# Feed-forward tail of an eight-core Trainium2 kernel: a PSUM bank for each down product, and TensorE's, ScalarE's and VectorE's tail written in another order

## The chip, the cores and the metric

The kernel runs on all 8 NeuronCores of one Trainium2 chip (trn2), four on each of its two dies. Each pair of cores computes one of four sequences: both cores of a pair do the whole sequence up to the keys and values of the attention, and each does its own half of the queries behind that. The cores do not talk to each other. The metric is the device time in microseconds of the slowest core; the time before is the median of 3 runs.

## The reference

The state is `x`, 4 sequences of 512 tokens by 512 channels. A layer is added to it four times, each one behind a "mix" of `x` with a side input (`cond` below):

```python
x = x + _L0_attn_ref(_L0_cond_ref(x, f, f, ...), ...)
x = x + _L0_ffn_ref(_L0_cond2_ref(x, f, f, ...), L0_ffn_w1, L0_ffn_w2)
x = x + _L1_attn_ref(_L1_cond_ref(x, f, f, ...), Wq, Wk, Wv, Wo)
x = x + _L1_ffn_ref(_L1_cond2_ref(x, f, f, ...), W, ln_w, ln_b)
```

The feed-forward layer that the change touches is the second of them:

```python
def bitlinear158(x, w):
    xn = simple_rms_norm(x)
    xq = ste(xn, activation_quant(xn))      # 8 bits for each token
    wq = ste(w, weight_quant(w))            # -1, 0 or 1
    return jnp.einsum('bsi,oi->bso', xq, wq)
h = jax.nn.gelu(bitlinear158(x, w1), approximate=False)     # 512 -> 2048
h = jax.nn.gelu(h, approximate=False)
return bitlinear158(h, w2)                                  # 2048 -> 512
```

A mix is a scan over the tokens forward and one backward, of `exp(f)` and of `exp(f)*f`, whose quotient is multiplied by `sigmoid(x)`. All of a mix but the sigmoid depends on the side input alone, so it can be computed ahead of `x`:

```python
num = nf + nb - ekv + euk * vf
den = df + db - ek + euk
base = jax.nn.sigmoid(r.astype(jnp.float32)) * (num / jnp.maximum(den, 1e-08))
```

## The kernel before

One program, written by hand for each engine, with semaphores for all waits. Each phase is a block; at its end stands a barrier over all engines (its branch is L1282 for the feed-forward phase). Order within an engine is the order of the code. `x` lies channels on partitions: 4 tiles of 128 channels by 512 tokens. Phases are the mamba layer, the feed-forward layer `ffn0_phase`, the attention `attn_phase`, and the last layer `ffn1_phase`.

`ffn0_phase` works on four tiles of 128 tokens, `t` = 0 to 3. For each tile:

- `up(t)` on TensorE: four groups of four products (L1368) into one of three banks `m1_ps`; ScalarE's `first(t)` reads each group with a gelu (L1452), then does the second gelu (L1456) and the sum of squares (L1460) on the whole row of 2048.
- VectorE's `second(t)`: the largest value (L1558), a chain of small operations on scales, three passes of the row (L1562, L1563, L1567). The last gives the quantised row `hqt`.
- `hidden(t)` on TensorE: 16 transposes of `hqt` into two banks (L1383). ScalarE's `placed(t)` copies both (L1466, two copies) to `hq` for tiles 0 to 2; for tile 3 VectorE does it (L1601, two copies).
- `down(t)` on TensorE: 16 products (L1392) into the one bank `m2_ps`, `fb[3]`. Since all four tiles use this bank, `down(t)` waits until ScalarE's `last(t-1)` has read it (`act_y`, L1390).
- ScalarE's `last(t)`: the product times its scale into `yo` (L1475).
- `out(t)` on TensorE: four transposes of `yo` back to channels (L1400) into the one bank `o_ps`, `fb[4]`; it waits for `last(t)` and for VectorE's `last(t-1)`, which reads the bank.
- VectorE's `last(t)`: adds the bank to `x` (L1572). ScalarE's `sigmoid(t)` (L1504) then makes the gate of the next mix, and VectorE's `gate(t)` (L1579) multiplies it into `cin`, the attention's input.

Beside that the phase computes the next mix (`after`, class `Cond`) in pieces put between the above: clamps and exponentials, products and sums on GpSimd (L165 to L180), four scans for each channel tile on VectorE (L220), the inverse of the denominator on ScalarE as a Ln and an Exp (L149, L152), and VectorE's quotient (L247). The scans of channel tile 3 come last, behind `second(3)`. Ln and Exp live in one table of ScalarE, gelu and sigmoid in two others, so ScalarE's code loads the table for Ln and Exp at L1496 and that for sigmoid at L1498, each by an ACT_TABLE_LOAD.

TensorE's order ahead of the change, from L1407 on:

```python
up(0); up(1); up(2)
hidden(0)
up(3)
hidden(1)
down(0)
hidden(2)
down(1)
out(0)
down(2)
hidden(3)
out(1)
down(3)
out(2)
out(3)
```

The attention begins behind the barrier with products of `cin` and the keys' weights on TensorE (L1742), and with the loads of the rotary table on SyncE's queue and of `wv` and `wo` on ScalarE's.

Of the kernel before, what the change touches and what calls it, by code (L numbers as in the profile page):

```python
# [26 lines left out]
P = 128  # L27
NCORES = 8
S, C = 512, 512
CT = C // P  # L30
# [1248 lines left out]
def ffn0_phase(nc, a, k):  # L1279


    with ExitStack() as c:  # L1282
# [32 lines left out]
        yo = work[:, 16:18, :]  # L1315
        fb = [c.enter_context(nc.psum_tensor(f"f_bank{i}", [P, 512], F32)) for i in range(7)]
        x_ps = [fb[i] for i in (0, 4, 3, 6)]
        m1_ps, m2_ps, o_ps = (fb[1], fb[2], fb[5]), fb[3], fb[4]
        xq_ps = fb[5][:, :].bitcast(BF16)
        hq_ps = [fb[i][:, :].bitcast(BF16) for i in (6, 0)]  # L1320

# [22 lines left out]
        def _(pe):  # L1344
# [29 lines left out]
            def hidden(t):  # L1374

                pe.wait_ge(dv_hq, t + 1)
                for i in range(2):
                    if t:

                        pe.wait_ge(hq_placed, 2 * t + i - 1)  # L1380
                    for j in range(8):
                        n = 8 * i + j
                        mm = nc.tensor.transpose(hq_ps[i][:, j * P:(j + 1) * P], hqt[:, t % 2, n * P:(n + 1) * P], k.identb[:, :])  # L1383
                    mm.then_inc(pe_hq, 1)

            def down(t):

                pe.wait_ge(hq_placed, 2 * t + 2)
                if t:
                    pe.wait_ge(act_y, t)  # L1390
                for i in range(IT):
                    mm = nc.tensor.matmul(m2_ps[:, :], hq[:, t % 2, i, :], w2q[:, i, :], start=(i == 0), stop=(i == IT - 1))  # L1392
                mm.then_inc(pe_m2, 1)

            def out(t):

                pe.wait_ge(act_y, t + 1)
                pe.wait_ge(dv_o, t)
                for j in range(CT):
                    mm = nc.tensor.transpose(o_ps[:, j * P:(j + 1) * P], yo[:, t % 2, j * P:(j + 1) * P], k.ident[:, :])  # L1400
                mm.then_inc(pe_o, 1)


# [12 lines left out]
            up(3)  # L1416
            hidden(1)
            down(0)
            hidden(2)
            down(1)  # L1420
            out(0)
            down(2)
            hidden(3)
            out(1)
# [5 lines left out]
        def _(act):  # L1430
# [31 lines left out]
            def placed(t):  # L1462

                for i in range(2):
                    act.wait_ge(pe_hq, 2 * t + i + 1)
                    nc.scalar.copy(hq[:, t % 2, 8 * i:8 * i + 8, :].rearrange("p j e -> p (j e)"), hq_ps[i][:, :]).then_inc(hq_placed, 1)  # L1466

            def last(t):

                act.wait_ge(pe_m2, t + 1)  # L1470
                act.wait_ge(dv_scale[1], t + 1)
                if t >= 2:

                    act.wait_ge(pe_o, t - 1)
                nc.scalar.activation(yo[:, t % 2, :], m2_ps[:, :], ACT.Copy, scale=sc[:, 1, 8, t:t + 1]).then_inc(act_y, 1)  # L1475

            nc.scalar.preload_act_table_set(EXP_LN)
            some(weights, 1)
# [11 lines left out]
            placed(0)  # L1490
            first(TT - 1)
            placed(1)
            placed(2)
            last(0)
            last(1)
            nc.scalar.preload_act_table_set(EXP_LN)  # L1496
            whole(later)
            nc.scalar.preload_act_table_set("sigmoid_and_others")  # L1498

# [27 lines left out]
        def _(v):  # L1527
# [41 lines left out]
            def last(t):  # L1569

                v.wait_ge(pe_o, t + 1)
                nc.vector.tensor_tensor(k.x[:, :, t * P:(t + 1) * P], k.x[:, :, t * P:(t + 1) * P],  # L1572
                                        o_ps[:, :].rearrange("p (j e) -> p j e", j=CT), ALU.add).then_inc(dv_o, 1)

            def gate(t):

# [18 lines left out]
                second(t)  # L1595
                some(later, DVE_PIECES[t + 1])
            last(0)

            for i in range(2):
                v.wait_ge(pe_hq, 2 * (TT - 1) + i + 1)  # L1600
                nc.vector.tensor_copy(hq[:, (TT - 1) % 2, 8 * i:8 * i + 8, :].rearrange("p j e -> p (j e)"), hq_ps[i][:, :]).then_inc(hq_placed, 1)  # L1601
            whole(later)
            for t in range(1, TT):
                last(t)
                gate(t - 1)
            gate(TT - 1)
            link.close()

# [607 lines left out]
```

## Time and profile before

| | us |
|---|---|
| median of 3 runs | 559.45 (558.19 to 559.76) |
| the profiled execution's own time | 561.77 |
| span of its slowest core (core 3), first to last instruction | 560.0 |
| spans of all eight cores | 559.2, 556.9, 558.6, 560.0, 548.1, 550.6, 548.7, 549.3 |
| TensorE busy, share of the span | 441.3, 79% |
| VectorE busy | 392.9, 70% |
| ScalarE busy | 257.1, 46% |
| GpSimd busy | 224.9, 40% |

The span is the time between a core's first and last instruction; 1.8 us lie around it. Busy times are sums over the whole program. The granted clock of TensorE is given as a share of full speed (2.4 GHz); 0.50 is the lower level, 1.2 GHz. The mean was 0.81 on cores 0 to 3 and 0.85 on cores 4 to 7. The feed-forward phase's tail, which the change is about, lies at 320 to 361.5 us on core 3.

### The profile page before, as it was taken

What the parts mean: (1) busy time and instruction counts of PE and PEld (TensorE: products, weight loads), DVE (VectorE), ACT (ScalarE), POOL (GpSimd) and SP (SyncE); (2) the same over time, 40 slices, a digit from 0 to 9 for tenths busy, and PEclk for the clock granted to TensorE, in tenths of its full rate; (3) what the DMA queues carried; (4) which work ended last, traced back from release to release, by engine and by line L of the source; (5) the groups of instructions that cost most, each with busy time, mean ns of one, the idle gap of its engine ahead of it and who ended that gap; (6) DMA issues with size and microseconds to landing.
All of it is one profiled execution on the core that took longest, in us unless ns stands there. A gap on an engine that the chain in (4) does not pass through costs nothing. (4 is left out here: it accounts for less than half of the span.)

```text
span 560.0 us, 7251 instructions; the slowest of 8 cores (548.1 to 560.0 us)
## 1 busy us (share of the span) xinstructions
PE 441.3 (79%) x2630; PEld 245.4 (44%) x2630; DVE 392.9 (70%) x639; ACT 257.1 (46%) x442; POOL 224.9 (40%) x214
## 2 busy tenths in 40 slices
PE   0269998779788888997374748799996789999977
PEld 0023433244456556342221423344784355565655
DVE  5997799746697898488789998303406786668643
ACT  4424623660545566373779946211113434544521
POOL 5773645627354576635042341001214643333300
PEclk9997998959755555887567667678997889999999
DMA  7990002000940000800760000096033100000001
GB/s 205 322 235 10 2 15 28 0 0 1 278 156 2 22 2 2 298 2 0 225 225 0 3 0 1 7 325 195 1 76 97 54 0 2 1 1 1 2 1 37
DMA packets 11944, 39.67 MB, mean 71 GB/s; under 512 B 4164, under 2 KB 6596, under 8 KB 10244
## 3 DMA queue, kind: packets, MB, share of 16 engines
q1 hardware_dynamic: 11620, 33.96, 20.8%
q10 hardware_dynamic: 288, 5.24, 2.7%
q8 instruction: 21, 0.34, 0.2%
q14 instruction: 15, 0.12, 0.1%
HBM read 35.33 MB, written 0.72 MB: 64 GB/s over the span
## 5 line engine op out<-in xcount | busy, mean ns | idle before, releaser
L570 PE MATMUL m_bank<-cin,big 128*128 128x512 f32 (+1 forms) x88 | 45.4, 661 | 24.3 <-DVE cin L247 24.3
L1912 POOL TENSOR_SCALAR work<-work,a_total 128x128 f32<-128x128 f32 (+3 forms) x64 | 36.0, 565 | 64.1 <-DVE a_total L1961 64.1
L1877 ACT ACTIVATE work<-a_bank,a_nmax 128x128 f32<-128x128 f32 (+3 forms) x64 | 33.7, 527 | 56.7 <-DVE a_nmax L1956 56.1
L1956 DVE TENSOR_REDUCE a_nmax<-a_bank 128x1 f32<-128x128 f32 (+3 forms) x64 | 30.9, 484 | 19.3 <-PE a_bank L1773 19.1
L898 ACT ACTIVATE m_late<-m_bank 128x512 f32<-128x512 f32 x32 | 18.9, 594 | 52.0 <-PE m_bank L671 52.0
L220 DVE TENSOR_TENSOR_SCAN work<-dve_bank,edges,work 128x512 f32<-128x512 f32 x32 | 39.8, 1273 | 0.6
L570 PEld LDWEIGHTS m_bank<-cin,big 128*128 128x128 f32 (+1 forms) x88 | 17.1, 204 | 51.0 <-issue 44.0
L220 DVE TENSOR_TENSOR_SCAN work<-dve_bank,work 128x512 f32<-128x512 f32 x32 | 37.7, 1206 | 0.9 <-POOL work L165 0.9
L1771 PE MATMUL a_bank<-a_keys,a_q 64*128 64x128 f32 (+3 forms) x128 | 28.1, 518 | 10.4 <-ACT work L1877 10.3
L1368 PE MATMUL f_bank<-big,f_xq 128*128 128x512 bf16 x64 | 23.2, 536 | 14.7 <-ACT f_h L1452 11.5
L570 PE MATMUL m_diag<-cin,big 128*128 128x512 f32 x64 | 31.1, 626 | 4.0 <-ACT m_y L833 4.0
L1815 PE MATMUL a_bank<-a_q,big 128*128 128x256 f32 x128 | 33.4, 388 | 0.2 <-ACT a_q L1865 0.2
L1901 POOL TENSOR_TENSOR work<-work,a_rope 128x512 f32<-128x512 f32 x8 | 12.7, 1616 | 50.7 <-DMA work<-work 27.7
L742 PE MATMUL m_diag<-m_late,m_xeo 64*32 64x64 f32 x1024 | 21.6, 307 | 11.6 <-DVE m_late L1146 6.0
L1786 PE MATMUL a_bank<-ident,work 128*128 128x128 f32 x160 | 27.9, 283 | 2.7 <-DVE work L1970 2.7
L1970 DVE COPY work<-a_bank 128x128 f32<-128x128 f32 (+3 forms) x48 | 22.9, 477 | 7.9 <-PE a_bank L1786 7.8
L1749 PE MATMUL a_bank<-big,wq 128*128 128x256 f32 x128 | 28.2, 382 | 0.0
L1749 PEld LDWEIGHTS a_bank<-big,wq 128*128 128x128 f32 x128 | 24.6, 192 | 4.0 <-issue 0.6
L742 PEld LDWEIGHTS m_diag<-m_late,m_xeo 64*32 64x32 f32 x1024 | 14.3, 153 | 25.1 <-issue 25.0
L1392 PE MATMUL f_bank<-big,f_hq 128*128 128x512 bf16 x64 | 21.4, 508 | 4.8 <-ACT work L1475 4.8
L695 PEld LDWEIGHTS m_bank<-m_xc,work 128*128 128x128 f32 x112 | 24.8, 323 | 0.8 <-issue 0.2
L695 PE MATMUL m_bank<-m_xc,work 128*128 128x64 f32 x112 | 24.2, 407 | 0.0
(309 smaller groups left out, 1061.8 us busy)
## 6 DMA issues: line engine op xcount, KB each, us to landing
big<-in_w1T SPq DMA_DIRECT2D x1, 4096.0 KB, 19.5
work<-in_w2T SPq DMA_DIRECT2D x2, 2048.0 KB, 9.4
wq<-in_wq SPq DMA_DIRECT2D x1, 4096.0 KB, 20.5
big<-in_wo ACTq DMA_DIRECT2D x1, 4096.0 KB, 22.5
big<-in_winT SPq DMA_DIRECT2D x1, 2688.0 KB, 17.5
big<-in_winT SPq DMA_DIRECT2D x1, 2048.0 KB, 19.9
m_wout<-in_woutT SPq DMA_DIRECT2D x1, 2048.0 KB
m_y<-in_fT SPq DMA_DIRECT2D x4, 256.0 KB, 4.5
```

What stands on the lines that cost most here:

```text
L220: nc.vector.tensor_tensor_scan(self.pair[:, x, q, way], decay, self.pair[:, x, q, way], begin, ALU.mult, ALU.add).then_inc(self.scanned, 1)
L570: mm = nc.tensor.matmul(out[0:width, :], win[:, i, first:first + width], cin[:, i, :], start=(i == 0), stop=(i == CT - 1))
L695: mm = nc.tensor.matmul(bank[STATE_BANK][:, n * CHUNK:(n + 1) * CHUNK], prev[:, n - 1, m * P:(m + 1) * P], xc[:, 9, n * CHUNK:(n + 1) * CH ...
L742: mm = nc.tensor.matmul(diag[32 * hp:32 * hp + 32, q, t * CHUNK:(t + 1) * CHUNK], xeo[64 * q:64 * q + 64, m % 2, par, t, 32 * hp:32 * hp + ...
L1368: mm = nc.tensor.matmul(m1_ps[n % 3][:, :], xq[:, t, i, :], w1q[:, i, o * 512:(o + 1) * 512], start=(i == 0), stop=(i == CT - 1))
L1749: mm = nc.tensor.matmul(out[:, h * OWN:(h + 1) * OWN], wq[:, i, m * P:(m + 1) * P], cin_own[:, i, :], start=(i == 0), stop=(i == CT - 1))
L1771: nc.tensor.matmul(bank[(n + par) % 3][:, 0:w], q[rows, i, t * P:(t + 1) * P], keys[rows, i // 2, 0:w], start=True, stop=False)
L1786: mm = nc.tensor.transpose(bank[3 + n % 2][:, j * P:(j + 1) * P], probs[:, n % NP_, j * P:(j + 1) * P], k.ident[:, :])
L1815: mm = nc.tensor.matmul(to, wo[:, 2 * i + h, o * P:(o + 1) * P], heads[:, :, h, :], start=False, stop=(i == QD - 1 and h == 1 and o % 2 == 1))
L1877: nc.scalar.activation(probs[:, n % NP_, 0:w], bank[n % 3][:, 0:w], ACT.Exp, bias=nmax[:, n % 8:n % 8 + 1], accum_out=total[:, n % 8:n % 8 ...
L1912: nc.gpsimd.tensor_scalar(probs[:, n % NP_, 0:w], probs[:, n % NP_, 0:w], total[:, n % 8:n % 8 + 1], 1.0, ALU.mult, ALU.mult).then_inc(poo ...
L1956: nc.vector.tensor_reduce(nmax[:, n % 8:n % 8 + 1], bank[n % 3][:, 0:w], AX.X, ALU.max, negate=True).then_inc(dv_max, 1)
```

## The change

- Each down product has a bank: `m2_ps` becomes `(fb[3], fb[1], fb[2], fb[5])`. The last three are the banks of the up products, so `down(t)` for `t` over 0 waits for the end of all first gelus (`act_first`, 16) in place of `act_y`.
- `out(t)` alternates between `fb[4]` and `fb[3]`, and waits for VectorE only from tile 2 on, and then for the tile two back.
- TensorE: `hidden(2)` moves behind `down(1)` and `out(0)`.
- ScalarE: the table for Ln and Exp is loaded behind `placed(1)`; then come `last(0)`, the inverses of the mix for channel tiles 0 to 2, `placed(2)`, `last(1)`, `placed(3)`, the inverse of channel tile 3, and the table for sigmoid.
- VectorE: the two copies of tile 3 are gone (ScalarE does them); `last(1)` moves ahead of the mix's quotients, and each `gate` comes one tile later.

```diff
-        m1_ps, m2_ps, o_ps = (fb[1], fb[2], fb[5]), fb[3], fb[4]
+        m1_ps, m2_ps, o_ps = (fb[1], fb[2], fb[5]), (fb[3], fb[1], fb[2], fb[5]), (fb[4], fb[3])
...
                 pe.wait_ge(hq_placed, 2 * t + 2)
                 if t:
-                    pe.wait_ge(act_y, t)
+
+                    pe.wait_ge(act_first, 4 * TT)
                 for i in range(IT):
-                    mm = nc.tensor.matmul(m2_ps[:, :], hq[:, t % 2, i, :], w2q[:, i, :], start=(i == 0), stop=(i == IT - 1))
+                    mm = nc.tensor.matmul(m2_ps[t][:, :], hq[:, t % 2, i, :], w2q[:, i, :], start=(i == 0), stop=(i == IT - 1))
...
                 pe.wait_ge(act_y, t + 1)
-                pe.wait_ge(dv_o, t)
+                if t >= 2:
+
+                    pe.wait_ge(dv_o, t - 1)
                 for j in range(CT):
-                    mm = nc.tensor.transpose(o_ps[:, j * P:(j + 1) * P], yo[:, t % 2, j * P:(j + 1) * P], k.ident[:, :])
+                    mm = nc.tensor.transpose(o_ps[t % 2][:, j * P:(j + 1) * P], yo[:, t % 2, j * P:(j + 1) * P], k.ident[:, :])
...
             down(0)
-            hidden(2)
             down(1)
             out(0)
+            hidden(2)
             down(2)
...
             placed(1)
+            nc.scalar.preload_act_table_set(EXP_LN)
+            last(0)
+            some(later, 6)
             placed(2)
-            last(0)
             last(1)
-            nc.scalar.preload_act_table_set(EXP_LN)
+            placed(3)
             whole(later)
             nc.scalar.preload_act_table_set("sigmoid_and_others")
...
             last(0)
-
-            for i in range(2):
-                v.wait_ge(pe_hq, 2 * (TT - 1) + i + 1)
-                nc.vector.tensor_copy(hq[:, (TT - 1) % 2, 8 * i:8 * i + 8, :].rearrange("p j e -> p (j e)"), hq_ps[i][:, :]).then_inc(hq_placed, 1)
+            last(1)
             whole(later)
-            for t in range(1, TT):
+            for t in range(2, TT):
                 last(t)
-                gate(t - 1)
+                gate(t - 2)
+            gate(TT - 2)
             gate(TT - 1)
```

How the instructions stand on TensorE, from the end of `hidden(1)`'s neighbour `up(3)` to the end of the phase (L1383 is `hidden`, L1392 and now L1393 `down`, L1400 and now L1403 `out`):

```order
 L1383 MATMUL f_bank<-identb,f_hqt 128x128 x16
-L1392 MATMUL f_bank<-big,f_hq 128x512 x16
+L1393 MATMUL f_bank<-big,f_hq 128x512 x32
+L1403 MATMUL f_bank<-ident,work 128x128 x4
 L1383 MATMUL f_bank<-identb,f_hqt 128x128 x16
-L1392 MATMUL f_bank<-big,f_hq 128x512 x16
-L1400 MATMUL f_bank<-ident,work 128x128 x4
-L1392 MATMUL f_bank<-big,f_hq 128x512 x16
+L1393 MATMUL f_bank<-big,f_hq 128x512 x16
 L1383 MATMUL f_bank<-identb,f_hqt 128x128 x16
```

`down(0)` and `down(1)` now stand in one row of 32, with `out(0)` behind them, and the transposes of tile 2 come behind both.

ScalarE before, from `placed(1)` and `placed(2)` (four copies in one row) to the last sigmoids (L1466 `placed`, L1475 `last`, L149 and L152 the inverse, L1504 the sigmoids):

```order
L1466 COPY f_hq<-f_bank 128x1024 x4
L1475 ACTIVATE work<-f_bank,f_sc 128x512 x2
L1496 ACT_TABLE_LOAD
...
L149 ACTIVATE work<-work 128x512
L152 ACTIVATE work<-work,lngain 128x512
L1498 ACT_TABLE_LOAD
L1475 ACTIVATE work<-f_bank,f_sc 128x512
```

ScalarE now, from the load of the table behind `placed(1)` to `last(2)` (L1469 `placed`, L1478 `last`):

```order
L1496 ACT_TABLE_LOAD
L1478 ACTIVATE work<-f_bank,f_sc 128x512
...
L149 ACTIVATE work<-work 128x512
L152 ACTIVATE work<-work,lngain 128x512
L1469 COPY f_hq<-f_bank 128x1024 x2
L1478 ACTIVATE work<-f_bank,f_sc 128x512
L1469 COPY f_hq<-f_bank 128x1024 x2
L149 ACTIVATE work<-work 128x512
L152 ACTIVATE work<-work,lngain 128x512
L1503 ACT_TABLE_LOAD
L1478 ACTIVATE work<-f_bank,f_sc 128x512
```

Three of the four inverses have moved ahead of `placed(2)`, and one, behind the new `placed(3)`, still stands ahead of the second table load and of `last(2)`.

VectorE from the additions to `x` to the end of the phase (L1572 and now L1577 `last`, L1601 the copies, L247 the quotients, L1579 and now L1584 `gate`):

```order
-L1601 COPY f_hq<-f_bank 128x1024 x2
...
+L1577 TENSOR_TENSOR x<-x,f_bank 128x4x128 x2
 L247 SCALAR_TENSOR_TENSOR mid<-work,cap 128x512 x4
...
+L1577 TENSOR_TENSOR x<-x,f_bank 128x4x128
+L1584 TENSOR_TENSOR cin<-cin,work 128x4x128
+L1577 TENSOR_TENSOR x<-x,f_bank 128x4x128
+L1584 TENSOR_TENSOR cin<-cin,work 128x4x128 x3
```

Behind the last addition to `x` there are now three gates; before there were two.

## Rows read from the trace of the kernel before

**Rows 1.** Spans of the cores: us, mean granted clock of TensorE.

```profile
core 0: 559.2 us, clock 0.812
```

**Rows 2.** Waits on core 3, 325 to 363 us: total, times, longest us.

```profile
ACT work L1475 <- PE f_bank L1392: 12.5, 2, 6.3
```

**Rows 3.** Timeline of TensorE, core 3: start us, us, instructions, idle before them and its releaser.

```profile
318.73 1.23 PE L1368 MATMUL f_bank<-big,f_xq 128*128 128x512 bf16 x4 [1.50 <-ACT f_h L1452]
...
320.83 4.37 PE L1392 MATMUL f_bank<-big,f_hq 128*128 128x512 bf16 x16
331.09 1.89 PE L1383 MATMUL f_bank<-identb,f_hqt 128*128 128x128 bf16 x16 [5.89 <-DVE f_hqt L1567]
334.82 6.01 PE L1392 MATMUL f_bank<-big,f_hq 128*128 128x512 bf16 x16 [1.84 <-ACT work L1475]
...
345.89 1.22 PE L1383 MATMUL f_bank<-identb,f_hqt 128*128 128x128 bf16 x16
...
350.23 6.65 PE L1392 MATMUL f_bank<-big,f_hq 128*128 128x512 bf16 x16 [2.58 <-ACT work L1475]
...
358.27 0.72 PE L1400 MATMUL f_bank<-ident,work 128*128 128x128 f32 x4 [0.87 <-DVE x L1572]
361.57 11.02 PE L1742 MATMUL a_bank<-cin,wk 128*128 128x512 f32 x18 [2.58 <-PEq L1282]
```

**Rows 4.** Timeline of VectorE, core 3.

```profile
329.81 1.23 DVE L1567 TENSOR_SCALAR f_hqt<-f_h 128x2048 bf16<-128x2048 f32 x1
...
337.19 1.23 DVE L1567 TENSOR_SCALAR f_hqt<-f_h 128x2048 bf16<-128x2048 f32 x1
...
343.33 0.66 DVE L1572 TENSOR_TENSOR x<-x,f_bank 128x512 f32<-128x512 f32 x1
...
347.83 2.73 DVE L247 SCALAR_TENSOR_TENSOR mid<-work,cap 128x512 f32<-128x512 f32 x4
...
359.03 0.69 DVE L1572 TENSOR_TENSOR x<-x,f_bank 128x512 f32<-128x512 f32 x1 [0.18 <-PE f_bank L1400]
359.63 1.47 DVE L1579 TENSOR_TENSOR cin<-cin,work 128x512 f32<-128x512 f32 x2
```

**Rows 5.** Timeline of ScalarE, core 3.

```profile
324.56 1.91 ACT L1466 COPY f_hq<-f_bank 128x1024 bf16<-128x1024 bf16 x2
...
333.98 0.70 ACT L1475 ACTIVATE work<-f_bank,f_sc 128x512 f32<-128x512 f32 x1
...
341.57 1.28 ACT L1496 ACT_TABLE_LOAD   x1
342.87 0.63 ACT L149 ACTIVATE work<-work 128x512 f32<-128x512 f32 x1
...
344.16 0.61 ACT L149 ACTIVATE work<-work 128x512 f32<-128x512 f32 x1
...
349.98 0.62 ACT L1504 ACTIVATE work<-x 128x512 f32<-128x512 f32 x1
```

**Rows 6.** Timeline of GpSimd, core 3: the sum that the last inverse reads.

```profile
342.32 1.27 POOL L176 TENSOR_TENSOR work<-work,f_rooms 128x512 f32<-128x512 f32 x1 [10.59 <-DVE work L220]
```

**Rows 7.** Timeline of TensorE, core 4: a pause with the clock kept.

```profile
313.19 1.04 PE L1368 MATMUL f_bank<-big,f_xq 128*128 128x512 bf16 x4 [2.05 <-ACT f_h L1452]
```

**Rows 8.** Timeline of VectorE, core 0.

```profile
341.36 0.66 DVE L1572 TENSOR_TENSOR x<-x,f_bank 128x512 f32<-128x512 f32 x1
...
356.53 1.47 DVE L1579 TENSOR_TENSOR cin<-cin,work 128x512 f32<-128x512 f32 x2
```

**Rows 9.** Timeline of TensorE, core 3, attention, at a clock of 0.81.

```profile
369.80 10.15 PE L1742 MATMUL a_bank<-cin,wk 128*128 128x512 f32 x19
```

**Rows 10.** Windows on core 3: busy us (instructions) of PE, PEld, DVE, ACT, POOL, then clock, DMA share, GB/s.

```profile
350.20:356.80 6.60, 6.58 (x17) 2.43 (x18) 1.56 (x3) 0.40 (x1) 0.00 (x0) 0.53 0.00 0
...
400.00:450.00 50.00, 41.88 (x211) 29.80 (x209) 23.08 (x51) 14.85 (x39) 18.97 (x22) 0.90 0.23 64
450.00:500.00 50.00, 46.88 (x282) 28.96 (x284) 34.81 (x102) 22.81 (x68) 17.03 (x32) 0.97 0.00 1
```

More of the change, by code:

```diff
@@ L1474, in last @@
                     act.wait_ge(pe_o, t - 1)
-                nc.scalar.activation(yo[:, t % 2, :], m2_ps[:, :], ACT.Copy, scale=sc[:, 1, 8, t:t + 1]).then_inc(act_y, 1)
+                nc.scalar.activation(yo[:, t % 2, :], m2_ps[t][:, :], ACT.Copy, scale=sc[:, 1, 8, t:t + 1]).then_inc(act_y, 1)
             nc.scalar.preload_act_table_set(EXP_LN)
@@ L1572, in last @@
                 nc.vector.tensor_tensor(k.x[:, :, t * P:(t + 1) * P], k.x[:, :, t * P:(t + 1) * P],
-                                        o_ps[:, :].rearrange("p (j e) -> p j e", j=CT), ALU.add).then_inc(dv_o, 1)
+                                        o_ps[t % 2][:, :].rearrange("p (j e) -> p j e", j=CT), ALU.add).then_inc(dv_o, 1)
             def gate(t):
```

## The prediction, made before the changed kernel ran

> **What bounds the kernel now.** I read the spans first: core 3 has the longest, 560.0 us, and core 0, with 559.2, is close enough to take its place [rows 1]. The profiled execution took 561.77 us against a median of 559.45, so I work out a difference on its spans and apply it to the median. Cores 0 to 3 set the time; cores 4 to 7 end some 10 us earlier.
>
> Then the waits of the tail [rows 2]: ScalarE stands 12.5 us for down products. TensorE in turn waits 1.84 and 2.58 us for ScalarE's `last` [rows 3]. The timelines show where. `hidden(2)` waits 5.89 us for the quantised row [rows 3], which VectorE ends at 331.04 [rows 4], although `hq` of tile 1 was placed at 326.47 [rows 5] and `down(1)` could have run then. `down(1)` starts at 334.82, 0.84 us after ScalarE's `last(0)` began [rows 3, 5], because the one bank had to be read; `down(3)` waits 2.58 us in the same way, behind a table load and four inverses. The pauses have a second price. `down(0)` took 4.37 us, `down(1)` 6.01 and `down(3)` 6.65 [rows 3], the last with a granted clock of 0.53, near the lower level of 1.2 GHz, which is 0.50 [rows 10]. The phase ends with VectorE's last gate at 361.10 [rows 4], and TensorE starts the attention 0.47 us later [rows 3]. The attention and all its loads are issued behind that barrier, so what the tail gains should move everything behind it.
>
> **What VectorE does not gain.** `second(2)`, `second(3)` and the last scans are one unbroken stretch on VectorE, which ends at 343.33 on core 3 [rows 4]. The change moves nothing in it, and its only waits on TensorE (for `hidden(0)` and `hidden(1)`) stay early. GpSimd's sum, which the last inverse needs, begins at 342.32 and takes 1.27 [rows 6]. So the new tail hangs on 343.33 and 343.59, whatever TensorE does.
>
> **TensorE's new chain, core 3.** `down(1)` starts when tile 1 is placed, 326.6, and takes 4.4 if the clock stays: to 331.0. `out(0)` (0.72 [rows 3]) ends at 331.5; its `last(0)` was done at 328.5 (326.47, a table load to 327.8, 0.7 for the copy [rows 5]). `hidden(2)` finds its row ready (331.04) and ends at 332.6. ScalarE's three inverses take 1.29 each, from one Ln to the next [rows 5], and end at 332.3; they hold `placed(2)` by perhaps 0.3 us. It ends at 334.2. `down(2)`: 334.3 to 338.7. `hidden(3)`: its row is ready at 338.42 [rows 4], so to 339.8, and `out(1)` to 340.3. `placed(3)` on ScalarE: 339.3 to 341.2. `down(3)`: 341.3 to 345.7, against 350.23 to 356.88 before. The moved work costs nothing on the path: the first table load and three inverses lie in ScalarE's former pause, and the two copies that ScalarE takes from VectorE last 1.9 us as on the other tiles. Without that cover the 5.2 us of load and inverses would come onto the path to `down(2)`.
>
> **The clock.** Pauses in this chain are 1.4 (ahead of `down(1)`), 1.7 (ahead of `down(2)`) and 1.0 us (ahead of `down(3)`). A pause of 1.50 left four products at 1.23 us on core 3 [rows 3], and one of 2.05 left four at 1.04 on core 4 [rows 7]; the one of 2.58 was followed by the lower level [rows 3, 10]. I take the high speed for all three products. The other bound: all at the lower level at first, `down(1)` at 6.01, the others at 6.65, the transposes at 1.89 instead of 1.22 [rows 3].
>
> **The new end, core 3.** ScalarE is now last. Ln of tile 3 at 343.6, Exp and table load: `last(2)` at 346.3 (1.4 and 1.3 [rows 5]). `out(2)` follows 0.84 after it, at 347.1. `last(3)` comes behind `sigmoid(0)`, at 347.5 (`last` and sigmoid follow each other at 0.6 [rows 5]); `down(3)`, done at 345.7, has 1.8 us of slack there. `out(3)` at 348.3, the last addition to `x` 0.76 later (358.27 to 359.03 [rows 3, 4]), at 349.1. Behind it stand three gates instead of two. Two end 2.07 us after that addition's start [rows 4], three 2.8: the reordering of the gates costs 0.7. VectorE is free for all this, since the quotients (2.73 [rows 4]) run from 344.7 to 347.4. End 351.9, against 361.10: a gain of **9.2 us**.
>
> **The sum.** On core 0 the scans end at 341.36 and the gates at 358.00 [rows 8]. With the same 8.55 us between both as on core 3, the new end is 349.9, a gain of 8.1. The new spans are 550.8 on core 3 and 559.2 - 8.1 = 551.1 on core 0, which now sets the time: 8.9 less than 560.0. At the entry of the attention TensorE's pause grows by 0.7, from 2.58. The first 18 products there took 11.02 us; at 0.534 each [rows 9] they would be 9.6, so 1.4 us were already lost to the lower level [rows 3]. A longer pause can cost between nothing and another 1.4; I take 0.4, nearer the row, since a pause of 2.58 already brings most of it. Net 8.5: 559.45 - 8.5 = **551.0 us**. The worse bound of the clock: `down(3)` ends at 352.5, `out(3)` at 354.2, the gates at 357.1, a gain of 4.0 and a time of 555.4. The better bound, 549.3, is no extra loss at the entry and the lowest run of before, 558.19 - 8.9.
>
> **A table load's price.** On ScalarE the load at 341.57 is followed by the Ln at 342.87, 1.30 us later [rows 5]; the sum uses that. The Trainium skill (ScalarE: Activation LUTs, "What ACT_TABLE_LOAD costs") gives some 1.28 us for the load and about 1.38 more for a drain, 2.66 for every switch. By that rule the sigmoid's load, which here stands on the path, would put 1.4 us more on the end and the time would be 552.4. The trace does not agree with the page here: no such gap stands in that row.
>
> **Rivals.**
> 1. *The clock falls in the tail after all* (for two or all three products). For it: the three pauses follow each other closely, and rows at such a rhythm are few. Against it: [rows 3, 7]. One slow product hides in the slack of 1.8 us; all give 555.4, two about 553.
> 2. *A table switch takes 2.7 us* on this path: 552.4. Against it, the row above.
> 3. *The change doesn't do what it says, or the gain is given back.* Should `placed(2)` come late because an inverse waits for GpSimd, or the attention start on something else than the barrier, the time would stay near 559.4. Against it: GpSimd's sums of tiles 0 to 2 precede the wait of 10.59 us ahead of 342.32, so they were done by 331.8 [rows 6], and TensorE's first product there follows the last gate by 0.47.
> 4. *Slower: the clock of cores 0 to 3 in the attention.* It was 0.90 at 400 to 450 us and 0.97 at 450 to 500 on core 3 [rows 10]. If the fuller tail held it at 0.81 to 500 us, TensorE's 41.88 busy us would become 46.5 and its 46.88 would become 56.1: 13.9 us more, less the 8.5 gained, 564.9. It decides from about 8.5 of these 13.9 us on, that is 0.81 until some 470 us. For it: the tail's products do stand closer. Against it: it is the same number of products, and the attention's own are the larger stretch. The Trainium skill (TensorE: Matmul & The Clock Gate, "Seeing it yourself") tells of a limit on peak current that takes a whole die to 13/16 when several of its cores multiply at once; by that rule 0.81 is the level of a die under load, which speaks against packing products closer. No row of one kernel can show whether the level would last longer.
>
> **How the numbers follow.** Forecast 0.78 (551.0). Rival 1: 0.11 (553 to 555.4). Rival 2: 0.02. Rival 3: 0.05 (559.4). Rival 4: 0.04 (564.9). The range 549.2 to 555.4 holds the first three and leaves out the last two. A measurement of this kernel can tell 0.3%, 1.7 us, from no change. Faster by more: 0.78 + 0.11 + 0.02 = 0.91, and 0.01 of rival 3 where it only takes a part, 0.92. Within: 0.04. Slower: 0.04.
>
> **What would show it.** On TensorE two down products close together with a pause of about 1.4 between them, each 4.4 us on a core whose clock is 0.81; `down(3)` ending 2.4 us behind the last scan; the row of ScalarE waiting for `down` falling from 12.5 us to under 2; a second table load that ends 2.9 us behind that scan with `last(2)` at once behind it; three gates in one row at the end, 8.6 us behind the scan. It is wrong if `down(1)` or `down(2)` takes 6 us, if the interval from the last scan to the last gate is much over 8.6, or if the attention, from its first product to the end, is longer than before by more than 1.5 us.

## The result, and the profile after

The changed kernel took **550.12 us** (median of 4 runs, 546.74 to 551.26) against 559.26 us for the kernel before beside it: a ratio of 0.9856, with a 95% interval of 0.9827 to 0.9884. The forecast was 551.0. Two later comparisons on other chips gave 0.998 (0.9927 to 1.0034) and 0.992 (0.984 to 1.0001); what stands behind that spread is told below. Medians are of all runs, ratios of those in the faster of the chip's two states only, and the profile of the kernel before was taken in the slower one, with cores 0 to 3 at a mean clock of 0.81 to 0.82. The traces agree much better than the times, so most of what follows is read from one interval: **from the end of the last scan on VectorE (L220) to the end of the last gate**. It was 16.5 us on cores 0 to 2 before, 17.7 on core 3, and 15.3 to 16.6 on cores 4 to 7. It is 8.0 us on seven cores now and 8.4 on one.

The slowest core of the profiled execution is core 4, with a span of 549.0 us; its clock is at full speed in the tail, where that of core 3 was 0.81 before. The two cores are thus not at one level, and 11.0 us is more than the change is worth at either. Against core 3 of before (560.0) they go so: the last scan ends 1.7 us earlier (341.73 for 343.42, work that the change does not touch), the interval is 9.6 us shorter, and the stretch from the last gate to the end is 0.3 us longer (199.2 for 198.9).

The last scans on VectorE, core 3 of before and then core 4 of the changed kernel; the interval starts at their ends, 343.42 and 341.73 us:

```profile
340.96 2.46 DVE L220 TENSOR_TENSOR_SCAN work<-dve_bank,edges,work 128x512 f32<-128x512 f32 x2
```

```profile
339.27 2.46 DVE L220 TENSOR_TENSOR_SCAN work<-dve_bank,edges,work 128x512 f32<-128x512 f32 x2
```

The waits of the tail, core 4, 318 to 352 us (total us, times, longest), for [rows 2]:

```profile
ACT f_hq L1469 <- PE f_bank L1383: 5.1, 2, 4.9
...
PE f_bank L1393 <- ACT f_hq L1469: 3.3, 3, 1.6
PE a_bank L1745 <- PEq L1282: 3.1, 1, 3.1
PE f_bank L1403 <- ACT work L1478: 2.7, 2, 2.3
ACT work L149 <- POOL work L176: 2.5, 1, 2.5
```

ScalarE's 12.5 us of waiting for down products are gone. It now waits for the transposes of `hidden`, and 2.5 us for GpSimd's sum of the last channel tile. TensorE's timeline on core 4 (start, us, instructions, idle before them), for [rows 3]:

```profile
318.78 4.76 PE L1393 MATMUL f_bank<-big,f_hq 128*128 128x512 bf16 x16
324.10 3.63 PE L1393 MATMUL f_bank<-big,f_hq 128*128 128x512 bf16 x16 [0.56 <-ACT f_hq L1469]
...
329.40 1.07 PE L1383 MATMUL f_bank<-identb,f_hqt 128*128 128x128 bf16 x16 [1.24 <-DVE f_hqt L1572]
332.04 4.95 PE L1393 MATMUL f_bank<-big,f_hq 128*128 128x512 bf16 x16 [1.57 <-ACT f_hq L1469]
...
339.45 3.63 PE L1393 MATMUL f_bank<-big,f_hq 128*128 128x512 bf16 x16 [1.13 <-ACT f_hq L1469]
345.38 0.66 PE L1403 MATMUL f_bank<-ident,work 128*128 128x128 f32 x4 [2.29 <-ACT work L1478]
346.47 0.66 PE L1403 MATMUL f_bank<-ident,work 128*128 128x128 f32 x4 [0.44 <-ACT work L1478]
350.23 8.30 PE L1745 MATMUL a_bank<-cin,wk 128*128 128x512 f32 x13 [3.10 <-PEq L1282]
```

`down(1)` starts 0.56 us behind `down(0)`, which was slow itself on this core (2.22 us behind it on cores 0 to 3 and 7, where it took 3.6), and `down(3)` ends at 343.08, 2.7 us before ScalarE reads it. But `down(2)` took 4.95 us and not 3.63: a clock that fell in the tail after all. ScalarE and VectorE, core 4, for [rows 5, 4]:

```profile
341.94 0.63 ACT L149 ACTIVATE work<-work 128x512 f32<-128x512 f32 x1 [2.54 <-POOL work L176]
342.60 0.72 ACT L152 ACTIVATE work<-work,lngain 128x512 f32<-128x512 f32 x1
343.34 1.28 ACT L1503 ACT_TABLE_LOAD   x1
344.63 0.69 ACT L1478 ACTIVATE work<-f_bank,f_sc 128x512 f32<-128x512 f32 x1
345.22 0.62 ACT L1509 ACTIVATE work<-x 128x512 f32<-128x512 f32 x1
345.74 0.68 ACT L1478 ACTIVATE work<-f_bank,f_sc 128x512 f32<-128x512 f32 x1
```

```profile
341.65 1.26 DVE L1577 TENSOR_TENSOR x<-x,f_bank 128x512 f32<-128x512 f32 x2
342.82 2.85 DVE L247 SCALAR_TENSOR_TENSOR mid<-work,cap 128x512 f32<-128x512 f32 x4
346.07 0.69 DVE L1577 TENSOR_TENSOR x<-x,f_bank 128x512 f32<-128x512 f32 x1 [0.40 <-PE f_bank L1403]
346.68 0.69 DVE L1584 TENSOR_TENSOR cin<-cin,work 128x512 f32<-128x512 f32 x1
347.28 0.68 DVE L1577 TENSOR_TENSOR x<-x,f_bank 128x512 f32<-128x512 f32 x1
347.87 1.89 DVE L1584 TENSOR_TENSOR cin<-cin,work 128x512 f32<-128x512 f32 x3
```

`last(2)` starts 1.29 us after the table load began, as 1.30 before, so no drain stands there. VectorE has a single pause of 0.40 us behind the scans: the sum of its pieces is nearly the whole interval.

### The profile page after: what moved, and what is told of

Read it like the earlier page. It is cut to its first block and busy times, and to the rows that moved or that the text cites. A ratio compares the mean times of both kernels' runs of the same rounds, so it can differ in the third digit from the quotient of the medians.

```text
span 549.0 us, 7249 instructions; the slowest of 8 cores (542.2 to 549.0 us)
## 1 busy us (share of the span) xinstructions
PE 431.4 (79%) x2630; PEld 243.7 (44%) x2630; DVE 392.6 (72%) x637; ACT 258.8 (47%) x444; POOL 225.0 (41%) x214
## 5 line engine op out<-in xcount | busy, mean ns | idle before, releaser
L570 PE MATMUL m_bank<-cin,big 128*128 128x512 f32 (+1 forms) x88 | 47.2, 683 | 24.3 <-DVE cin L247 24.3
L220 DVE TENSOR_TENSOR_SCAN work<-dve_bank,edges,work 128x512 f32<-128x512 f32 x32 | 39.8, 1272 | 0.6
L220 DVE TENSOR_TENSOR_SCAN work<-dve_bank,work 128x512 f32<-128x512 f32 x32 | 37.7, 1206 | 0.9 <-POOL work L165 0.9
L1774 PE MATMUL a_bank<-a_keys,a_q 64*128 64x128 f32 (+3 forms) x128 | 29.6, 544 | 9.8 <-ACT work L1880 9.8
L570 PE MATMUL m_diag<-cin,big 128*128 128x512 f32 x64 | 32.4, 648 | 1.7 <-ACT m_y L833 1.7
L1368 PE MATMUL f_bank<-big,f_xq 128*128 128x512 bf16 x64 | 20.8, 490 | 15.9 <-ACT f_h L1455 12.8
L1789 PE MATMUL a_bank<-ident,work 128*128 128x128 f32 x160 | 29.3, 294 | 2.3 <-DVE work L1973 2.3
L742 PE MATMUL m_diag<-m_late,m_xeo 64*32 64x64 f32 x1024 | 19.3, 277 | 14.8 <-DVE m_late L1146 8.3
L742 PEld LDWEIGHTS m_diag<-m_late,m_xeo 64*32 64x32 f32 x1024 | 12.8, 137 | 26.5 <-issue 26.3
L1818 PEld LDWEIGHTS a_bank<-a_q,big 128*128 128x128 f32 x128 | 22.5, 194 | 2.3 <-ACT a_q L1868 0.3
## 6 DMA issues: line engine op xcount, KB each, us to landing
big<-in_winT SPq DMA_DIRECT2D x1, 2688.0 KB, 18.2
```

The source lines that it names most:

```text
L220: nc.vector.tensor_tensor_scan(self.pair[:, x, q, way], decay, self.pair[:, x, q, way], begin, ALU.mult, ALU.add).then_inc(self.scanned, 1)
L570: mm = nc.tensor.matmul(out[0:width, :], win[:, i, first:first + width], cin[:, i, :], start=(i == 0), stop=(i == CT - 1))
L742: mm = nc.tensor.matmul(diag[32 * hp:32 * hp + 32, q, t * CHUNK:(t + 1) * CHUNK], xeo[64 * q:64 * q + 64, m % 2, par, t, 32 * hp:32 * hp + ...
L1774: nc.tensor.matmul(bank[(n + par) % 3][:, 0:w], q[rows, i, t * P:(t + 1) * P], keys[rows, i // 2, 0:w], start=True, stop=False)
L1789: mm = nc.tensor.transpose(bank[3 + n % 2][:, j * P:(j + 1) * P], probs[:, n % NP_, j * P:(j + 1) * P], k.ident[:, :])
L1818: mm = nc.tensor.matmul(to, wo[:, 2 * i + h, o * P:(o + 1) * P], heads[:, :, h, :], start=False, stop=(i == QD - 1 and h == 1 and o % 2 == 1))
```

## The experiments

Experiments 1 to 4 ran on one chip, 5 to 8 on a second, 9, 10 and `changed_again` on a third and `changed_third` on a fourth; each time is given beside that of the kernel before on the same chip. The changed kernel itself did not run on the first two, so there it is compared by its interval in the other profiles: 8.03 us at full clock and 8.12 at 0.81, or 8.3 to 8.4 where `down(1)` was slowed. Intervals are from the last scan to the last gate, "at 0.81" and "at full clock" by the level that a core had in the tail.

**1. Banks alone** (`banks_only`): the kernel before with

```diff
-        m1_ps, m2_ps, o_ps = (fb[1], fb[2], fb[5]), fb[3], fb[4]
+        m1_ps, m2_ps, o_ps = (fb[1], fb[2], fb[5]), (fb[3], fb[1], fb[2], fb[5]), (fb[4], fb[3])
...
-                    pe.wait_ge(act_y, t)
+                    pe.wait_ge(act_first, 4 * TT)
...
-                pe.wait_ge(dv_o, t)
+                if t >= 2:
+                    pe.wait_ge(dv_o, t - 1)
```

> The kernel before with the banks alone (a bank for each down product, two for the outputs, and their waits); all orders as before. Measured by the interval from the end of the last scan to the end of the last gate: 17.8 us on core 3 and 15.4 us on core 4 before, 8.1 us in the changed kernel. My theory (each part takes its own wait away; banks free down(1) and down(3)): 11.7 us, that is down(3) starting 2.5 us after the last scan, and some 6 of the 9.5 us gained. Rival (the order of ScalarE is what counts, since last(2) stands behind a table load and four inverses): 15 us or more, under 2 us gained. Rival (banks are everything): under 9 us.

558.63 us against 563.06, ratio 0.993 (0.9911 to 0.995). The interval is 10.16 us on the cores at 0.81, against 16.5 before: 6.4 us, a little more than expected. On cores 2 and 3, at full clock, it is 10.9 to 11.1, against 15.3 to 16.6: some 4.3 us, since `down(3)` took 5.1 to 5.3 us there behind pauses of 2.3 and 2.7. TensorE, core 4:

```profile
328.17 1.89 PE L1383 MATMUL f_bank<-identb,f_hqt 128*128 128x128 bf16 x16 [5.94 <-DVE f_hqt L1568]
329.85 5.54 PE L1392 MATMUL f_bank<-big,f_hq 128*128 128x512 bf16 x16
...
335.75 4.38 PE L1392 MATMUL f_bank<-big,f_hq 128*128 128x512 bf16 x16
...
342.33 4.38 PE L1392 MATMUL f_bank<-big,f_hq 128*128 128x512 bf16 x16 [0.63 <-DVE f_hq L1602]
```

`down(1)` no longer waits for the bank, and `down(3)` starts 1.8 us behind the scans and not 6.9. Its pause is 0.63 us here, and it keeps its speed as well.

**2. All but the banks** (`one_bank`): the changed kernel with the same lines put back.

> The changed kernel with one bank for the down products and one for the outputs again, and the waits of before on them; all orders as changed. My theory: down(3) must wait for last(2), which ends up behind the last inverse and the table load, so it starts 3.8 us after the last scan; the interval from the last scan to the last gate is 12.5 us at a clock of 0.81 (11.7 at 1.0) in place of 8.1, and the time some 4 us longer than the changed kernel's. Rival (the order alone brings the gain): 8 to 9 us.

562.86 us against 563.06, ratio 1.0004 (0.9984 to 1.0024): no gain in time is left. The interval is 15.7 us on the typical core (14.5 to 16.4), 3.2 more than expected. TensorE, core 4:

```profile
324.05 5.67 PE L1392 MATMUL f_bank<-big,f_hq 128*128 128x512 bf16 x16 [2.20 <-ACT work L1475]
...
333.47 4.36 PE L1392 MATMUL f_bank<-big,f_hq 128*128 128x512 bf16 x16 [2.17 <-ACT work L1475]
...
343.74 6.41 PE L1392 MATMUL f_bank<-big,f_hq 128*128 128x512 bf16 x16 [3.18 <-ACT work L1475]
```

Every down product waits for ScalarE's read of the one before. I had counted the waits and left out the clock: behind pauses of 2.20 and 3.18 us the products took 5.67 and 6.41 us, not 4.4. The first makes `hidden(3)` and ScalarE's copies of tile 3 late, and `last(2)` with them (3.8 us behind the scan, not 2.9); the second lies on the path with 2.0 us.

**3. Tile 3's copies back on VectorE** (`copies_vector`): the changed kernel without `placed(3)` on ScalarE, and between VectorE's `last(0)` and `last(1)`

```diff
             last(0)
+            for i in range(2):
+                v.wait_ge(pe_hq, 2 * (TT - 1) + i + 1)
+                nc.vector.tensor_copy(hq[:, (TT - 1) % 2, 8 * i:8 * i + 8, :].rearrange("p j e -> p (j e)"), hq_ps[i][:, :]).then_inc(hq_placed, 1)
             last(1)
```

> The changed kernel with tile 3's two copies back on VectorE, behind the scans and the first addition. My theory: down(3) then starts 2.0 us after the last scan and not 2 us ahead of it; TensorE's slack of 1.8 to 2.7 us is used up, and the interval from the last scan to the last gate is 10.4 us at a clock of 0.81 (9.6 at 1.0) against 8.1. Rival (the copies cost nothing, since ScalarE's chain bounds the end): 8.1 to 8.5.

558.87 us against 563.06, ratio 0.9936 (0.9917 to 0.9955). The interval is 11.8 to 12.4 us at 0.81 and 11.5 at full clock, 4.1 and 3.5 more than in the changed kernel. `down(3)` starts 1.83 us behind the scans, nearly as expected, but:

```profile
344.64 6.05 PE L1393 MATMUL f_bank<-big,f_hq 128*128 128x512 bf16 x16 [5.03 <-DVE f_hq L1604]
```

The copies waited behind the scans, TensorE stood for 5.03 us, and the product then took 6.05 us and not 4.38. So the copies' place is worth 4 us, of which some 1.7 are the clock.

**4. The inverses as one piece behind `placed(3)`** (`inverses_last`): the changed kernel with

```diff
-            nc.scalar.preload_act_table_set(EXP_LN)
             last(0)
-            some(later, 6)
             placed(2)
             last(1)
             placed(3)
+            nc.scalar.preload_act_table_set(EXP_LN)
             whole(later)
```

> The changed kernel with the table load and all four inverses behind placed(3), as one piece. My theory: three inverses more stand between placed(3) and the sigmoid's table, last(2) starts 2.8 us later, and the interval from the last scan to the last gate is 10.9 us against 8.1. Rival (VectorE's own work behind the scans bounds the end): 9.0 or less, as VectorE has some 7.7 us of additions, quotients and gates there in any case.

559.49 us against 563.06, ratio 0.9929 (0.9895 to 0.9962), interval 11.1 us. ScalarE's `last(2)` starts 5.55 us behind the scans and not 2.90. The 2.65 us, and the 3.0 at the end, are close to the 2.8 expected, with all down products behind `down(0)` at full speed for their level; ScalarE's queue is on the path.

**5. VectorE's end in the order of before** (`gates_before`): the changed kernel with

```diff
-            last(1)
             whole(later)
-            for t in range(2, TT):
+            for t in range(1, TT):
                 last(t)
-                gate(t - 2)
-            gate(TT - 2)
+                gate(t - 1)
             gate(TT - 1)
```

> The changed kernel with VectorE's end written as before: the additions of tiles 1 to 3 behind the quotients, each with the gate of the tile before it behind it, so two gates and not three stand behind the last addition. The prediction's term: three gates in place of two cost 0.7 us, so the interval from the last scan to the last gate would fall from 8.03 to 7.4 us. Rival (VectorE works without a pause from the scans to the end, so the order of its pieces is worth nothing): 7.9 to 8.3.

556.77 us in one run, against 564.08. The interval is 8.32 us on all eight cores, against 8.12 in the changed kernel at the same level of 0.81. The rival holds: three gates behind the last addition cost nothing, and the new order saves 0.2 us. VectorE has the same pieces to do in either order.

**6. `down(3)` issued twice** (`down3_twice`):

```diff
-                for i in range(IT):
+                for i in list(range(IT)) * (2 if t == TT - 1 else 1):
```

> The changed kernel with the 16 products of down(3) issued twice (the second pass starts the sum afresh, so the output stays the reference's). It adds 3.6 us of TensorE at full clock, 4.4 at 0.81. My theory: TensorE ends down(3) 2.6 us (1.9 at 0.81) before ScalarE could read it, so only the rest shows: the interval from the last scan to the last gate grows from 8.03 to 9.1 us at full clock and to 10.4 at 0.81. Rival (TensorE is on the path): 11.6 and 12.4.

559.61 us (median of 3 runs) against 564.08. All cores were at 0.81. `down(3)` took 8.58 us for 4.38, 4.2 more; the interval grew to 10.6 us on the cores where it had started at -2.2 us, 2.5 more. So TensorE had 1.7 us of slack there. On four cores an earlier product had been slowed, `down(3)` started at -0.7 to -0.9 us, and the interval was 11.9 to 12.1.

**7. Outputs earlier, two gates on GpSimd** (`early_out2`): the changed kernel with `o_ps` as `(fb[4], fb[3], fb[1], fb[2])`, `last(2)` ahead of `placed(3)`, `out(2)` ahead of `down(3)`, `last(3)` ahead of the sigmoids, VectorE's `last(1)` and `last(2)` ahead of the quotients, and on GpSimd

```diff
             whole(later)
+            for t in range(2):
+                tokens = slice(t * P, (t + 1) * P)
+                pool.wait_ge(after.sigmoid, 2 * CT + t + 1)
+                nc.gpsimd.tensor_tensor(cin[:, :, tokens], cin[:, :, tokens], work[:, 0:CT, tokens], ALU.mult).then_inc(after.ready, 1)
```

> A further step: last(2) ahead of placed(3) and out(2) ahead of down(3), with a bank for each output; last(3) ahead of all sigmoids; the first three additions directly behind the scans; the gates of tiles 0 and 1 on GpSimd. If VectorE's own work behind the scans (7.7 us) bounds the end, taking two gates off it brings the last gate from 8.03 to 6.7 us behind the last scan. Rival (the chain of ScalarE, last(2) at +2.9 us, bounds it): 8.0. A second rival: GpSimd's gates slow VectorE's beside them, and it ends at 7.3 or later.

558.97 us against 564.08, ratio 0.99 (0.9866 to 0.9933); interval 7.77 us on six cores and 8.2 to 8.3 on two. The second rival holds. VectorE and GpSimd, core 3:

```profile
350.93 2.58 DVE L1585 TENSOR_TENSOR cin<-cin,work 128x512 f32<-128x512 f32 x2
```

```profile
349.93 3.03 POOL L1530 TENSOR_TENSOR cin<-cin,work 128x512 f32<-128x512 f32 x2 [2.79 <-ACT work L1507]
```

VectorE's two gates took 2.58 us beside GpSimd's, 0.91 and 1.75, and 0.82 to 0.93 and 1.75 on cores 0, 1, 2, 4 and 5; each takes 0.63 to 0.69 alone. VectorE has no pause there, so these 1.3 us account for the 1.1 between the 6.7 forecast and the 7.77: what was taken off VectorE was given back by the engine beside it. The addition just ahead, which reads one operand from a bank, kept its 0.69 us while GpSimd was at work. On the two cores with 8.2 to 8.3 `down(2)` had been slowed.

**8. TensorE kept at work** (`filler`): the changed kernel with unused products

```diff
+            def filler(n):
+                for i in range(n):
+                    nc.tensor.matmul(fb[0][:, :], hq[:, 1, i % IT, :], w2q[:, i % IT, :], start=True, stop=True)
...
             down(3)
+            filler(6)
             out(2)
             out(3)
+            filler(9)
```

> The changed kernel with TensorE kept at work: 6 products into a free bank between down(3) and out(2), 9 behind out(3), results unused. The tail's end stays at 8.0 to 8.1 us behind the last scan. Theory of the clock (the 3.0 us pause ahead of the attention brings the lower level, seen as products at 0.85 us): the first 32 attention products, 17.5 to 18.9 us in the changed kernel, take 1.5 to 2 us less. Rival (the level at the entry does not depend on that pause, or the whole die falls to 0.81 sooner under the added work): no gain, within 0.5 us.

556.47 us against 564.08, ratio 0.9877 (0.9847 to 0.9906). All cores were at 0.81. The first 32 attention products took 17.07 us on every core, against 18.2 to 19.0 in `gates_before` on the same chip: 1.1 to 1.9 us less. The interval stayed at 8.12 on five cores, but grew to 9.3 to 9.4 on three: there `down(2)` had been slowed, `down(3)` ended late and the six products then stood in front of `out(2)`.

**9. Work behind `out(3)` only** (`filler_end`): as in 8, with `filler(8)` behind `out(3)` and none before it.

> The changed kernel with 8 products into a free bank behind out(3) and none ahead of out(2). Theory (the pause ahead of the attention sets the level there, the one ahead of out(2) doesn't): the first 32 attention products take 17.1 us as with both fillers, the last gate stays at 8.1 us behind the last scan on every core, and the time is 1 to 2 us under the changed kernel's. Rival (the pause of 2.3 us ahead of out(2) is what brings the level down): the first 32 products take 18.2 us or more, and the time is the changed kernel's.

554.09 us against 560.55, ratio 0.9929 (0.986 to 0.9999); the changed kernel on the same chip had 555.21. The interval is 8.0 to 8.4 us. All cores were at full clock in the entry, and the first 32 products took 14.0 to 14.1 us; on the changed kernel's full-clock cores on the same chip they took 15.9 to 17.0. The number expected was for 0.81; the effect, 1.9 us or more, is the one expected. But the eight products are not free. TensorE, core 0:

```profile
343.77 3.19 PE L1410 MATMUL f_bank<-big,f_hq 128*128 128x512 bf16 x8
347.41 14.07 PE L1751 MATMUL a_bank<-cin,wk 128*128 128x512 f32 x32 [0.45 <-PEq L1282]
```

They ended 0.4 us behind the last gate (346.57), so the attention began 0.84 us behind it (0.72 to 1.23 on the others) and not 0.47 as in the changed kernel. Net of that they gained 1.1 us or more. Windows of 16 us from the attention's start, core 0 of `filler_end` and then of the changed kernel (columns as in [rows 10]):

```profile
347.40:363.40 16.00, 15.99 (x37) 7.22 (x38) 0.00 (x0) 2.34 (x4) 0.00 (x0) 0.99 0.99 295
```

```profile
349.60:365.60 16.00, 16.00 (x33) 6.98 (x34) 0.00 (x0) 1.75 (x3) 0.00 (x0) 0.87 1.00 356
```

The clock at the entry is 0.99 and not 0.87. The two kernels' times overlap in their runs, so that this version beats the changed one is shown in the trace of the entry and not in the time of the slowest core. The spans of single cores bear it out: among those with a mean clock of 0.84 or more the median is 539.1 us here and 542.0 for the changed kernel on this chip.

**10. The kernel before, with its pauses filled** (`before_filler`): 16 unused products behind `down(0)`, with a wait for all first gelus ahead of them, since they write a bank of the up products, and 6 ahead of `down(3)`.

> The kernel before with TensorE kept at work in its pauses: 16 products between down(0) and hidden(2), 6 between out(1) and down(3), results unused; no wait of the tail is taken away. It shows what the clock alone was worth: if down(1) takes 4.4 instead of 6.0 us and down(3) 4.4 instead of 5.4 to 6.6, the interval from the last scan to the last gate falls from 16.5 to 13.8 us. That would be 2.7 of the 8.5 us gained. Rival (the clock was worth nothing, all came from the order and the banks): 16.0 or more.

558.77 us against 560.55, ratio 0.997 (0.9889 to 1.0051). The interval is 14.7 us at 0.81 (16.5 before) and 13.8 at full clock (15.3 before). `down(3)` kept its speed, `down(1)` did not (5.67 us at 0.81, behind a pause of 2.17):

```profile
335.18 5.67 PE L1392 MATMUL f_bank<-big,f_hq 128*128 128x512 bf16 x16 [2.17 <-ACT work L1483]
...
350.24 4.36 PE L1392 MATMUL f_bank<-big,f_hq 128*128 128x512 bf16 x16 [1.01 <-ACT work L1483]
```

With the waits left in place, the clock that could be had back was worth 1.5 to 1.8 us, less than the 2.7 expected, as `down(1)` stayed slow at both levels (5.7 to 5.8 us at full clock). So this is a lower bound for what the clock was worth. On its full-clock cores the attention's first 32 products took 13.97 us although the pause ahead of them was 2.59 as before, against 15.67 in the kernel before. So experiment 9's theory is too narrow: work some microseconds further back can also keep the level, at full clock; on the cores at 0.81 they took 18.4, as before.

**11 and 12. The changed kernel again** (`changed_again`, `changed_third`).

> The changed kernel again, beside the two others on one chip. The interval from the last scan to the last gate is 8.0 to 8.4 us again, and 16.5 us for the kernel before; the time is 7 to 9 us under that of before, as first measured.

555.21 us against 560.55, ratio 0.998 (0.9927 to 1.0034). The interval is 8.0 to 8.4 us on all cores.

> The changed kernel a third time, with more runs, since the first comparison gave a ratio of 0.9856 and the second 0.998 with an interval of 0.9927 to 1.0034, while the traces of both show the same 8.0 to 8.4 us from the last scan to the last gate. If the second ratio was low because the granted clock in the attention moved the runs of both kernels by more than the gain, this one is 0.983 to 0.99. Rival (the gain in the tail is given back behind it): 0.995 or more, with the stretch from the last gate to the end longer than before at the same clock (before: 195 us on cores with a mean clock of 0.85, 199 to 201 at 0.81).

556.11 us against 562.57, ratio 0.992 (0.984 to 1.0001); interval 8.0 to 8.3. The medians of 11 and 12 runs are 5.3 and 6.5 us under those of the kernel before. Beside `changed_again` the kernel before took 552.1 to 562.4 us and once 570.8, the changed kernel 552.8 to 556.9 and once 576.2; beside `changed_third` they took 555.7 to 564.4 and 552.6 to 561.5. So neither ratio is settled to better than half a per cent.

The time is that of the slowest of eight cores, and whether a core is at 0.81 is worth more to it than the change. The spans of single cores with a like clock say more (medians over all runs, us, number of spans in brackets):

| mean clock of the core | before | changed | less |
|---|---|---|---|
| 0.84 or more, chip of `changed_again` | 548.6 (137) | 542.0 (56) | 6.6 |
| 0.80 up to 0.83, chip of `changed_again` | 558.2 (46) | 552.0 (19) | 6.2 |
| 0.84 or more, chip of `changed_third` | 549.0 (59) | 541.8 (26) | 7.2 |
| 0.80 up to 0.83, chip of `changed_third` | 559.2 (60) | 551.3 (56) | 7.9 |

The gain is there on both chips and at both levels. What probably pulls the ratio up to 0.998 is which levels the eight cores had: in 5 of 25 runs of the kernel before every core had a mean clock of 0.83 or more, and these took 552.1 to 554.6 us; in none of the 11 runs of the changed kernel did all of them.

From the last gate to the end, cores of `changed_again` took 193.4 to 195.5 us at full clock and 200.0 and 202.1 at 0.81 (cores 4 and 5), those of the kernel before 195.0 to 195.1 (cores 4 to 7) and 198.9 to 201.2 (cores 0 to 3). At the same level it is the same length: the gain is not given back there. In the profile of `changed_third` it was 210.9 to 212.6 us on cores 4 to 7; core 5 of it, 450 to 500 us, and then core 4 of the kernel before:

```profile
450.00:500.00 50.00, 48.92 (x266) 29.04 (x265) 29.05 (x90) 21.31 (x62) 14.98 (x28) 0.81 0.00 1
```

```profile
450.00:500.00 50.00, 47.24 (x301) 29.25 (x297) 34.53 (x103) 23.62 (x70) 16.69 (x32) 1.00 0.01 1
```

A clock held at 0.81 as far as 500 us does happen, and costs more than the whole gain; it is what rival 4 described. In the first profile and in that of `changed_again` the clock at 450 to 500 us was 1.00. The kernel before has such long runs as well, the one of 570.8 us with two cores at 568.9 and 569.1. Whether the changed kernel brings a low level more often stays open: 64% of its cores had a mean clock of 0.84 or more beside `changed_again` and 27% beside `changed_third`, against 69% and 43% of those of the kernel before, in too few runs to tell.

## Why the prediction was right, and where it was not

- **The path through VectorE and ScalarE held.** The last scans did not move against VectorE's own work, and the new tail hangs on them. `last(2)` was put 3.0 us behind the scan and starts 2.90 behind it; `down(3)` was put to end 2.4 us behind it and ends 1.3 to 2.3 us behind it in the first profile, and 2.1 at 0.81 in `inverses_last`. Experiments 1, 3 and 4 took the parts out singly, and each cost its place on the path.
- **The interval** was put at 8.55 us and is 8.03, or 8.12 at 0.81, the level of the forecast. The step that failed is "the reordering of the gates costs 0.7": the three gates end 2.48 us behind the start of the last addition, where 2.8 was put, and experiment 5 shows that the reordering as a whole saves 0.2: I had counted the gates behind the last addition, and not that VectorE would do the same sum of work in either order with hardly a pause. `early_out2` shows the same from the other side: with an earlier `out(2)` and two gates off VectorE, it gained 0.3 us.
- **The clock step failed as well, at next to no cost.** I took the high speed for all three products. In the profile of the changed kernel one of them was slowed on seven of eight cores, `down(2)` to between 4.7 and 5.3 us on six and `down(1)` to 5.31 on core 7, for 3.63. Behind like pauses others kept their speed: on core 0 `down(1)` took 3.63 us behind 2.22. The slack that the prediction gave TensorE (1.8 us at 0.81; 1.7 by experiment 6) took the slow one in; only on core 7 did 0.4 us show. This is the part of rival 1 that came true, one slow product and not two.
- **The entry of the attention.** The pause grew by 0.5 us, from 2.58 to 3.1, where 0.7 was expected. The price was put at 0.4 us and came out anywhere from nothing to 2.4. At 0.81 the first 32 products took 18.25 and 18.38 us in `changed_again` (cores 4 and 5) and 19.04 and 18.78 in `changed_third` (cores 0 and 1), against 18.2 to 18.4 before. On cores whose tail was at full clock they took 15.4 to 17.7 in `changed_third`, 15.9 to 17.0 in `changed_again` and 16.6 to 18.1 in the first profile, against 15.67 before. Experiments 8 and 9 show that there were 1.1 to 1.9 us to be had there. In the first profile the whole stretch from the last gate to the end was 196.7 to 199.2 us, against 195.0 to 195.1 on the full-clock cores before: there more than the 1.5 us that the prediction named as a sign against it was given back, and in `changed_again` nothing. How much of it is the pause and how much the level, which was 0.86 there at 360 to 380 us and 1.00 on the full-clock cores before, stays open.
- **The sum.** The gain on core 0 was put at 8.1 us in the tail; at 0.81 the interval fell from 16.5 to 8.1, 8.4 us. Net of the entry 8.5 was forecast and 9.1 measured in the first comparison. That the time came within 0.9 us of the forecast is in part luck: the step of the gates erred one way and the entry the other, and the levels differed. The slowest cores of the profile before were at a mean clock of 0.81 to 0.82, while no core of the changed kernel's four runs was under 0.829. On cores of like clock the two other chips show 6.2 to 7.9 us.
- **The table load** costs 1.29 us on the path, as put. The 2.66 us that the Trainium skill gives for every switch (ScalarE: Activation LUTs, "What ACT_TABLE_LOAD costs") does not agree with the trace after either: `last(2)` starts 1.29 us after the load began. So rival 2 did not happen.
- **Where the gain came from.** At 0.81, of 8.4 us: the banks alone bring 6.4, everything but the banks 0.8, and the clock alone in the old order 1.8. Taking a part out of the changed kernel costs 7.6 (banks), about 4.1 (copies), 3.0 (inverses) and 0.2 (gates). These don't add up to 8.4: the parts share waits, and in `one_bank` and `copies_vector` the product behind the longer wait was slowed as well, by 2.0 and 1.7 us. At full clock the whole is 7.3 us on most cores (15.3 to 8.03), and the banks alone bring some 4.3.

## What to carry to other kernels

Where engines pass tiles around a ring, count the queue of each engine from the one stretch that cannot move, and give every product whose bank another engine must read a bank of its own before changing orders: here the orders were worth little without it. When pricing a wait of TensorE, add the slower product behind it; when pricing a reordering on an engine that has no pause, expect nothing. And read a gain of 1% from an interval in the trace over all cores, and from the spans of cores with a like clock, as the clock of the stretches behind it can move single runs by more.

## What the runs showed of the hardware

- A pause of TensorE can be paid twice. Behind pauses of 2.2, 3.2 and 5.0 us, 16 products of 128x512 bf16 took 5.67, 6.41 and 6.05 us at the 0.81 level, against 4.38 behind 0.63 us. But the pause just ahead isn't all: `down(2)` was slowed behind 1.57 us on core 4 of the changed kernel, and took 4.36 us, unslowed, behind 2.17 us in `one_bank`. My bound from two rows, that a pause up to 2.05 us keeps the clock, was no rule.
- Some unused products in the pauses pay: 8 products of 128x512 behind the tail's last transposes held up the next stage by 0.3 to 0.8 us, and took 1.9 us or more off its first 32 products.
- Two VectorE multiplications of 128x512 f32 took 0.91 and 1.75 us beside two of the same shape on GpSimd, and 0.63 to 0.69 each alone; an addition with one operand in a PSUM bank kept its 0.69.
- The cores of one die need not show one level: in the profile of `changed_again`, at 360 to 380 us of their own spans, cores 4 and 5 had a granted clock of 0.81, cores 6 and 7 of 1.00.
